# Unequal token shares, with a program of its own for each place in the sequence

## The edit

The four shares of a sequence become 1280, 1024, 896 and 896 tokens, with halos of 0, 1280, 2048 and 2048. A class `Part` holds the sizes of a share, and the order of work, the buffers and the programs of the five engines are built for each of three parts; at the start each engine branches on the number of its core. The part with 1280 tokens does the feed-forward in two passes of 640 tokens and loads W1, W2 and Wo in each; F1 groups are 320, 512 or 448 columns wide. Spectra without prior blocks use fewer blocks and fewer products. In the normalization a tile's statistics no longer run one tile further ahead, save for their first quarter; the first six token tiles release key and value groups one tile earlier. The bias tables take 14 operations instead of 56 and are made ahead of the first weight load. The third feature tile may start from token tile 7 on, segment by segment.

```diff
+class Part:
+    def __init__(self, name, own, stretches, passes, period, main_slots, early_slots):
...
+        self.first = [sum(stretches[:t]) for t in range(self.ns)]
+        self.halo = self.first[-1]
+        self.cols = sum(stretches) + 2
+        self.ntile = sum(stretches) // P + 1
+        self.kseg = [pieces(n + 2) for n in stretches]
+        self.vseg = [pieces(n) for n in stretches]
...
+        self.fw = passes[0][1] // 2
+        self.nt = passes[0][1] // P
...
+PARTS = (
+    Part("a", 1280, (1280,), ((0, 640), (640, 640)), 118, 6, 0),
+    Part("b", 1024, (1280, 1024), ((0, 1024),), 184, 4, 2),
+    Part("c", 896, (1024, 1024, 896), ((0, 896),), 208, 4, 2),
+)
+PART_OF = (0, 1, 2, 2)
+STARTS = (0, 1280, 2304, 3200)
...
     for i in range(AHEAD):
         put(pos, "LS", i)
         put(pos, "LN", i)
-    put(pos, "LS", AHEAD)
-    for i in range(NTILE):
+    for i in range(q.ntile):
         put(pos, "LT", i)
-        if i + AHEAD + 1 < NTILE:
-            put(pos, "LS", i + AHEAD + 1)
         n = 0
-        while todo and todo[0][0] <= i and n < 2:
+        ready = i + 1 if i < 6 else i
+        while todo and todo[0][0] <= ready and n < 2:
             group(*todo.pop(0)[1])
             n += 1
         if fill and fill[0][0] <= i:
             group(*fill.pop(0)[1])
-        if i + AHEAD < NTILE:
+        if i + AHEAD < q.ntile:
+            put(pos, "LS", i + AHEAD)
             put(pos, "LN", i + AHEAD)
...
+            late = max(tiles_for(end), 7)
+            fill.append((late, (kind, LEAD - 1, t, s)))
...
                 g.dma_start(out=tab[:, 0:128], in_=tab_in[:, 0:128]).then_inc(s_id, 16)
+                tables()
                 load_block(0)
-                tables()
...
                     elif kind == "LN":
+                        if i + 1 < q.ntile:
+                            statistics(i + 1, 0)
...
+                second(0)
+                for p in range(1, len(q.passes)):
+                    t.wait_ge(s_ob, 4 * q.nt * p - 4)
+                    for fc in range(FC * p, FC * (p + 1)):
+                        for th in range(2):
+                            main(("F1", fc, th))
+                    second(p)
...
+        def by_core(engine, k):
+            place = engine.partition_id() % CPB
+            with engine.If(place < 1):
+                parts[0][k](engine)
+            with engine.Else():
+                with engine.If(place < 2):
+                    parts[1][k](engine)
+                with engine.Else():
+                    parts[2][k](engine)
```

More of the change, by code:

```diff
@@ L64, with pieces, rows_of, third @@
[L64 to L67, removed]
+O_CONST = 207424
+O_KVT, KVT_BYTES = 0, 6144
+def pieces(n, top=512):
+    k = -(-n // top)
+    w = -(-n // k)
+    w += w % 2
+    return [(a, min(w, n - a)) for a in range(0, n, w)]
+def rows_of(n, top=512):
+    return [(a, min(top, n - a)) for a in range(0, n, top)]
+class Part:
+    def __init__(self, name, own, stretches, passes, period, main_slots, early_slots):
+        self.name, self.own, self.stretches, self.passes = name, own, stretches, passes
+        self.period = period
+        self.ns = len(stretches)
+        self.first = [sum(stretches[:t]) for t in range(self.ns)]
+        self.halo = self.first[-1]
+        self.owncol = self.halo + 2
+        self.cols = sum(stretches) + 2
+        self.ntile = sum(stretches) // P + 1
+        self.kseg = [pieces(n + 2) for n in stretches]
+        self.vseg = [pieces(n) for n in stretches]
+        if stretches[0] == 1280:
+            self.kseg[0] = [(0, 342), (342, 470), (812, 470)]
+            self.vseg[0] = [(0, 384), (384, 448), (832, 448)]
+        self.nb = [-(-n // BLK) for n in stretches]
+        self.boff = [sum(self.nb[:t]) for t in range(self.ns)]
+        self.nblk = sum(self.nb)
+        self.zero = int(self.halo < KLEN)
+        self.nbx = self.nblk + self.zero
+        self.nwin = self.nbx - 1
+        self.nxw = self.nwin + self.zero
+        self.nown = -(-own // BLK)
+        self.b0 = self.nblk - self.nown
+        self.ntap = min(8, self.nblk)
+        self.pairs = []
+        for f in range(0, self.nown, 2):
+            n = min(2, self.nown - f)
+            b = self.b0 + f
+            if self.zero:
+                self.pairs.append((f, n, min(8, b + n), b + 1))
+            else:
+                self.pairs.append((f, n, 8, b - 1))
+        self.npair = len(self.pairs)
+        self.hsplit = rows_of(self.ntap * P)
+        self.bsplit = [(t, o, n) for t in range(self.ns) for o, n in rows_of(self.nb[t] * P)]
+        self.nh, self.nbf = len(self.hsplit), len(self.bsplit)
+        self.njobs = 4 * (self.nh + self.nbf)
+        self.kvbuf = 2 if 2 * 256 * self.nblk <= KVT_BYTES // 2 else 1
+        self.fw = passes[0][1] // 2
+        self.nt = passes[0][1] // P
+        self.nout = 4 * self.nt * len(passes)
+        self.lt = max(stretches)
+        self.o_xnt = O_KVT + KVT_BYTES
+        self.o_ring = self.o_xnt + 32 * self.cols
+        self.o_t = self.o_ring + 4096 * main_slots
+        self.tb = 2 * self.lt
+        self.o_pm = self.o_t + 12 * self.tb
+        self.pb = 512 * max(self.nb)
+        self.o_free = self.o_pm + 2 * self.pb
+        sizes = dict(b=512 * self.nbx, x=768 * self.nxw, hcd=1024 * self.ntap, hx=512 * self.ntap,
+                     h=512 * self.ntap + 256, hf=512 * self.ntap,
+                     prod=768 * max(n * nt for _, n, nt, _ in self.pairs), z=1024 * self.nown,
+                     qt=6 * own)
+        self.o_b = O_CONST - sum(sizes.values())
+        at = self.o_b
+        self.o = {}
+        for k, n in sizes.items():
+            self.o[k] = at
+            at += n
+        assert self.o_free <= self.o_b
+        self.main_slots, self.early_slots = main_slots, early_slots
+        self.slots = [self.o_ring + 4096 * i for i in range(main_slots)]
+        self.slots += [self.o["z"] + 4096 * i for i in range(early_slots)]
+        row = 2 * passes[0][1]
+        self.row = row
+        u = 4 * 4 * self.fw
+        if len(passes) > 1:
+            self.o_ln = self.o_free
+            self.nx, self.nxp = 0, 0
+            self.o_a = self.o_t
+            self.na = FC
+            self.o_u = self.o_a + FC * row
+            assert self.o_u + u <= self.o_b
+            self.o_y = self.o_b
+            self.o_xb = self.o_y + 32 * passes[0][1]
+            self.o_ob = self.o_xb + 6144
+            self.o_bob = self.o_ob + 6144
+            assert self.o_bob + 2048 <= O_CONST
+            self.slots3 = []
+        else:
+            self.o_ln = self.o_b
+            self.nx = 16 * (self.halo // own)
+            self.nxp = 4 if self.halo % own == 256 and own == 1024 else 0
+            self.o_u = self.o_t
+            self.o_a = self.o_u + u
+            self.na = (self.o_b - self.o_a) // row
+            self.na = min(self.na, FC - self.nx - self.nxp)
+            self.o_ac = self.o_b
+            at = self.o_ac + row * (FC - self.nx - self.nxp - self.na)
+            self.o_xb = at
+            at += 6144
+            self.o_ob = self.o_u
+            if u >= 8192:
+                self.o_bob = self.o_u + 6144
+            else:
+                self.o_bob = at
+                at += 2048
+            self.slots3 = [O_KVT]
+            while at + 4096 <= O_CONST and len(self.slots3) < 4:
+                self.slots3.append(at)
+                at += 4096
+        assert self.o_ln + 45568 <= (self.o["z"] if early_slots else O_CONST)
+        self.row_pm = self.nx + self.nxp + max(0, (self.o_pm - self.o_a) // row)
+        self.row_conv = FC if len(passes) > 1 else self.nx + self.nxp + self.na
+        self.order = make_order(self)
+    def third(self, e, t):
+        return LEAD * t + e if e < LEAD else self.ns * e + t
+    def spectrum_job(self, kind, c, h, r):
+        half = self.njobs // 2
+        return self.njobs * c + half * h + (self.nh * r if kind == "HF"
+                                            else 2 * self.nh + self.nbf * r)
+    def levels(self, jp):
+        m, out = self.pairs[jp][2], []
+        while m > 1:
+            half = -(-m // 2)
+            out.append((half, m - half))
+            m = half
+        return out
+    def products(self, c, h, jp):
+        each = [5 + 3 * len(self.levels(j)) for j in range(self.npair)]
+        return sum(each) * (2 * c + h) + sum(each[:jp])
@@ L129, in prepare_in_maps @@
         b = c // CPB
-        t0 = NOWN * (c % CPB)
-        slab = np.zeros((COLS, D), dtype=np.float32)
-        lo = t0 - OWN
+        q = PARTS[PART_OF[c % CPB]]
+        lo = STARTS[c % CPB] - q.owncol
+        slab = np.zeros((max(p.cols for p in PARTS), D), dtype=np.float32)
         src_lo = max(lo, 0)
-        slab[src_lo - lo:, :] = x[b, src_lo:t0 + NOWN, :]
+        slab[src_lo - lo:q.cols, :] = x[b, src_lo:lo + q.cols, :]
         mine = cst.copy()
-        for r, first in enumerate((-KLEN - 1, -KLEN, -NOWN, 0)):
-            mine[:, C_M + r] = 1.0 if t0 + first >= 0 else 0.0
```

(192 more changed lines are left out.)

810 lines of the change are left out of this document (392 added, 418 removed).

## The computation

```python
xn = layernorm(x)
q, k, v = xn @ Wq.T + bq, xn @ Wk.T + bk, xn @ Wv.T + bv
q, k = dwconv3(q), dwconv3(k)              # 3 causal taps per feature
kv = k * v
y  = causal_conv(kv, ssm_kernel)           # 2048 taps per feature, by FFT
y  = (y + kv * D_skip) * q
attn = y @ Wo.T + bo                       # 2048 -> 2048
h  = xn @ W1.T                             # 2048 -> 8192
a  = gelu(0.1 * clip(round(10 * h), -32768, 32767))
out = x + attn + a @ W2.T                  # 8192 -> 2048
```

## The kernel as it stood

| what | value |
|---|---|
| median of 3 runs | 1955.22 us (1954.73 to 2027.79) |
| profiled execution, its own time | 1953.82 us |
| its span, slowest core | 1952.1 us (cores from 1947.9) |
| TensorE busy | 1903.0 us, 97% |
| VectorE busy | 1036.8 us, 53% |
| ScalarE busy | 741.3 us, 38% |
| GpSimd busy | 128.9 us, 7% |
| granted TensorE clock, mean of a core | 0.997 to 0.999 |

### Its profile

The page is one execution under the profiler, slowest core; times in us unless marked ns, Lnnn a source line. Parts: engine busy times, 40 slices in busy tenths (PEclk is TensorE's granted clock), DMA queues, the critical chain, the costliest instruction groups (busy, mean ns, idle before and its releaser), DMA issues.

```text
span 1952.1 us, 29345 instructions; the slowest of 8 cores (1947.9 to 1952.1 us)
## 1 busy us (share of the span) xinstructions
PE 1903.0 (97%) x10192; PEld 976.1 (50%) x10192; DVE 1036.8 (53%) x1928; ACT 741.3 (38%) x1428; POOL 128.9 (7%) x270
## 2 busy tenths in 40 slices
PE   3899999999999999999999999999999999999999
PEld 2555555555555555554444444444444444444444
DVE  7783587888888878888888883222100100101001
ACT  3565655665566565655545543333200000000000
POOL 4000000000000000000000000000100000000100
PEclk9999999999999999999999999999999999999999
DMA  8753334344443343336555544444774744744742
GB/s 233 211 169 62 63 65 77 72 77 77 71 78 62 66 80 55 61 74 118 88 96 89 98 80 76 76 74 85 135 168 81 154 84 97 146 76 109 135 75 70
DMA packets 148754, 188.55 MB, mean 97 GB/s; under 512 B 105858, under 2 KB 105986, under 8 KB 145538
## 3 DMA queue, kind: packets, MB, share of 16 engines
q0 software_dynamic: 30240, 110.02, 34.0%
q1 hardware_dynamic: 118372, 76.67, 15.4%
HBM read 258.91 MB, written 25.17 MB: 146 GB/s over the span
## 4 chain that ended last, share of the span: by engine, by line
PE 93%; DVE 2%; DMA 2%; issue 1%; ACT 1%; DVEq 0%; SPq 0%; ACTq 0%
PE ps L602 60%; PE ps L659 23%; PE ps L673 6%; PE ps L626 2%; DMA lnx<-x_slab 2%; PE ps L638 1%; PE ps L615 1%; DVE stat L804 1%; ACT xnT L715 0%; PE ps L584 0%; DVE lnn L820 0%; DVE prod L884 0%; ACT t L696 0%; DVE prod L890 0%; DVE stat L807 0%
## 5 line engine op out<-in xcount | busy, mean ns | idle before, releaser
L602 PE MATMUL ps<-xnT,w 128*128 128x512 bf16 (+1 forms) x6656 | 1252.7, 346 | 15.5 <-ACT xnT L715 14.5
L602 PEld LDWEIGHTS ps<-xnT,w 128*128 128x128 bf16 x6656 | 644.2, 97 | 596.6 <-issue 19.9
L937 DVE TENSOR_TENSOR ob<-ps,xb 128x512 f32<-128x512 f32 x32 | 22.1, 691 | 449.6 <-PE ps L673 449.6
L890 DVE TENSOR_TENSOR prod<-prod 128x1024 bf16<-128x1024 bf16 (+2 forms) x576 | 224.3, 467 | 0.0
L659 PE MATMUL ps<-r,xnT 128*128 128x512 bf16 x1024 | 221.7, 379 | 0.0
L659 PE MATMUL ps<-r,a 128*128 128x512 bf16 x1024 | 221.7, 379 | 0.0
L777 ACT ACTIVATE u<-ps,small 128x512 f32<-128x512 f32 x128 | 88.3, 691 | 213.2 <-PE ps L602 202.4
L659 PEld LDWEIGHTS ps<-r,a 128*128 128x128 bf16 x1024 | 100.2, 98 | 120.8
L659 PEld LDWEIGHTS ps<-r,xnT 128*128 128x128 bf16 x1024 | 100.2, 98 | 120.8
L884 DVE TENSOR_TENSOR prod<-xw,hx 128x2048 bf16<-128x2048 bf16 x128 | 150.7, 1220 | 0.0
L918 DVE TENSOR_SCALAR u<-u 128x512 f32<-128x512 f32 x128 | 54.7, 427 | 165.8 <-ACT u L777 165.8
(11 more groups left out here) (71 smaller groups left out, 1173.9 us busy)
## 6 DMA issues: line engine op xcount, KB each, us to landing
w<-w POOLq DMA_DIRECT2D x64, 512.0 KB, 5.7
r<-w POOLq DMA_DIRECT2D x64, 512.0 KB, 7.8
lnx<-x_slab SPq DMA_DIRECT2D x24, 1024.0 KB, 7.5
pm_sp<-pm SPq DMA_DIRECT2D x48, 256.0 KB, 3.0
hb<-hl POOLq DMA_DIRECT2D x16, 544.0 KB, 10.4
w<-wk POOLq DMA_DIRECT2D x16, 512.0 KB, 10.0
w<-wv POOLq DMA_DIRECT2D x16, 512.0 KB, 6.4
w<-wq POOLq DMA_DIRECT2D x16, 512.0 KB, 6.6
```

Source lines behind the costliest of these rows:

```text
L602: mm = t.matmul(bank(j % 4)[:, :n], wt[:, P * k:P * (k + 1)], xnT[:, k, c0:c0 + n], start=(k == 0), stop=(k == 15))
L890: v.tensor_add(p2[:, :, 0:half], p2[:, :, 0:half], p2[:, :, half:2 * half]).then_inc(s_pr, 1)
```

## On the chip

Faster: a run takes 4.1% less time than it did.

The kernel takes 1879.18 us (median of 4 runs, 1868.29 to 1907.66) where it took 1955.11 us beside it: 0.9589 of the time, interval 0.954 to 0.9637. That is faster by 4.1%; 8.3% was forecast, and the range of 1768 to 1830 us does not hold it.

What follows compares the result with a forecast made beforehand. TensorE was taken to bound the kernel: 1751 us busy on the first core plus 42 us idle (start 27, end 10, branch and turn 5) gave 1793 us, between 1768 and 1830.

Steps and rivals of the forecast that it cites:

- The column count: Matmul columns each core streams through TensorE, counted from source: 4.477 million before, then 4.120, 4.046 and 4.073 million.
- the old rate: TensorE's 2.352 columns per ns of busy time, kept for the changed kernel: busy 1751, 1720 and 1732 us.
- about 9 us elsewhere: TensorE's idle time in the kernel before, outside its first three stretches of 50 us.
- 10 us for the end: Idle time put at the end of the first core's run, part of its 42 us.
- Which core sets the end: The first core of a sequence (1280 tokens) ends last at 1793 us; a core with 24 tiles at 1778.
- It should still keep up: VectorE's spectral work: smaller on the first core, unchanged on the last two, whose period is 4% shorter; it keeps pace.
- the idle time of the start: TensorE waiting for normalized tokens, 31.3, 5.4 and 3.4 us in three 50 us stretches; 27 us forecast on the first core.
- the branch and the turn between the passes: Branch to the core's program plus the first core's turn between its two passes: 5 us idle together.
- The feared weight stream: First core reads feed-forward weights twice, 512 KB per 4.3 us instead of 6.9; DMA share from 0.45 to about 0.72.
- The forecast's worst case: Weight blocks landing one behind another, 5.7 us each: 288 blocks cost 1.4 us more each, kernel about 2195; slower 0.03.

## Afterwards

### Why the prediction was right in its direction and wrong in its size

**The column count held, and the rate nearly so.** The forecast had each core's matmul columns fall from 4.477 million to 4.05 to 4.12 million and, at the old rate of 2.352 per ns, TensorE busy for 1732 us on the cores with 896 tokens. As changed such a core (core 7) was busy for 1750.6 us, and with the loop of the last stage put back to its old order, for 1737.9 us with the same matmuls; 12.7 of the 19 us above the forecast went with the lower clock. This is why the kernel is faster: TensorE's busy time fell by 152 us, from 1903.0 us on the slowest core of before to 1750.6, while idle time rose by 61 us, from 49.1 to 110.5.

**The step that failed: "about 9 us elsewhere" and 10 us for the end.** The forecast took the idle time outside the start over from the kernel before and did not follow the rewritten loop of the last stage; it came to 46 us of idle time for a core with 896 tokens, where core 7 had 110.5, and 72.5 with that loop put back. The loop now finishes the seven or eight outputs of a column group within one weight block, 0.9 us apart instead of 3.5. Each needs a block of x, a sum and a store through three buffers; VectorE was seen waiting 7.74 us for the next block of x. TensorE waits for the sums 25.4 us in all on a core with 896 tokens and 38.8 us on one with 1024, and the end drains for 14 us behind the last matmul (3.6 us with the loop put back). **This is the main cause of the miss:** with only that loop put back, the kernel took 0.938 of the time before instead of 0.959 (a median of 1836.1 us instead of 1879.2), and core 2 (896 tokens) fell from 1857.5 to 1809.1 us. That is about 40 us, half of what the forecast missed by.

**The clock raised the price of a wait.** At such a wait and behind it, the granted clock was 0.85 and 0.53 in two stretches of 5 us, the second close to the lower of its two levels (1.2 and 2.4 GHz), where it had been 1.00 ahead of the wait. Of the 50.7 us that core 7 got back with the loop put back, 38.0 were idle time and 12.7 were the same matmuls running faster. The Trainium skill's TensorE: Matmul & The Clock Gate, "HAM oscillation — how this bites in real kernels", tells of matmuls that lose their clock at waits that come back with every block; the trace agrees, with waits that come back with every column group: behind the first three, the clock fell to 0.53, 0.50 and 0.69 in stretches of 5 us.

**Which core sets the end.** The forecast named the core with 1280 tokens, at 1793 us, and put those with 896 at 1778. As changed the latter ended last in the profiled execution, at up to 1881.1; 13.3 us of that were a single wait for a transposed block of keys times values, which was not followed. With the loop of the last stage put back the 1280-token cores do set the end, in three of four executions, but at 1834 us in the profiled one. Of the 41 us above the forecast, 11 are busy time (1762.3 against 1751), and 30 idle (71.6 against 42). The largest piece is in the middle, which the forecast took as full: 19.2 us idle from 200 to 800 us, where TensorE waits for VectorE between the inverse transforms. "It should still keep up" was wrong there, although VectorE was busy for only 458.6 of these 600 us. Wider spacing of these steps in the order of work, 130 instead of 118, took the wait from 23.0 to 19.2 us only, and 150 moved idle time behind the first product. Whether the order in VectorE's queue or the single PSUM bank of these transforms holds it was not tried.

**The start.** The forecast had the idle time of the start shrink from 40 to 27 us on the first cores and charged 5 us for the branch and the turn between the passes. The start shrank less: 35.8 us in the first 150 (core 0, as changed). The first product began at 30.22 us instead of 34.34, although the first load left 1.7 us later; of the edits that could do this (each tile normalized right behind its statistics, the products released one tile earlier, fewer operations for the bias tables) none was run alone. The turn cost core 0 a wait of 9.0 us as changed, and none with the loop of the last stage put back. On the cores with 896 tokens the start grew: their first load left at 12.31 us instead of 1.07, and TensorE was idle for 61.5 us of the first 200 instead of 44.2 us. With their program first in the code they began at 2.72 us and idled for 51.2 us. The rest lies in the token stage, where transposes now wait 15 to 19 us for ScalarE's evictions, which they did not in the kernel before; the products wait 8 us for the same evictions, where they waited 14.5.

**The feared weight stream did little harm.** Reading the weights twice took the share of the DMA engines on core 0 (1280 tokens) to 0.71 to 0.74 in most of the first product of its second pass, as estimated (0.72), and to 0.83 in the second product, with TensorE full (900 to 1100 us; the last three numbers are clock, DMA share and GB/s):

```profile
900.00:1100.00 200.00, 199.05 (x910) 90.68 (x927) 12.93 (x20) 0.00 (x0) 24.38 (x46) 1.00 0.83 150
```

With the loop of the last stage put back, TensorE waited 5.5 us in all for weight blocks on that core, in two waits. The forecast's worst case, blocks that land only one behind the other and a kernel of 2195 us, did not come.

### What to carry to other kernels

When work is shared out anew, the matmul columns give the gain well; the loss is to be looked for where the diff changes the order in which results are finished. Results that come in a burst need buffers for the burst: a loop order that finishes one output per 3.5 us hid the loads of x (a median of 5.3 us to landing) behind three buffers, and one per 0.9 us did not (7.4 us). Only the order was put back here; more buffers were not tried. A wait on TensorE that comes back is to be priced at more than its length, here 13 us of slower matmuls beside 38 us of idle time.

### What the runs showed of the hardware

Each `Else` that an engine took on its way to its program delayed the program by some 3 to 7 us: the first DMA left at 2.7 to 2.8 us with none (1.07 in the kernel without a branch), 5.6 to 6.4 with one, 8.5 to 12.9 with two, and its issue then took 2.2 to 4.3 us instead of 0.36. With one `Else` it made no difference how far back the program stood. The Trainium skill's Advanced Engine Details and Errata, "Control Flow Timing", has about 51 ns for a branch and 108 ns for a compare and branch; here a jump taken at the start cost far more, and the measurement decides.

The traces also show packets on two DMA queues that the profile marks as instruction. Ahead of the first load there were none on any core that took no `Else`, 5 on every core that took one, and 15 or 16 on every core that took two, in all six profiled executions with the branch. In the changed kernel, core 1 up to 5.99 us and core 2 up to 12.31 us (packets, MB, share of 16 engines; core 0 has no such line up to 2.73 us):

```profile
q14 instruction: 4, 0.03, 2.0%
q8 instruction: 1, 0.02, 1.9%
```

```profile
q14 instruction: 13, 0.11, 6.6%
q8 instruction: 3, 0.05, 3.0%
```

The same page's "ISA Cache" speaks of a cache with two lines of 256 instructions. That the delay is the loading of code fits these packets; no run changed the amount of code alone, so the cause is not shown.
